# Attention's output kept with dims on partitions, packed through DRAM for the output matmuls, with the sums inverted apart

## The edit

The "o" entry goes. The copied output of a unit, 17 rows for each of the 4 heads, is stored to DRAM by the SyncE queue. From there the 64 value rows are read back into `units`, two units to 128 partitions, and the sums are read as 128 x 32 numbers, which VectorE inverts. The inverses are stored to DRAM and read back, each head's row spread over 16 partitions, and GpSimd multiplies one pair of units at a time, 128 x 1024. The output matmuls then take their stationary operand from `units`, and the stage has no gather, transposes or copies. The last unit's inversion and the last pair's multiplication lie in the output stage; its second batch (tile 8 and on) waits for them.

```diff
-OUT_AT = 6
+INVERT_AT = 12
+PACKED = GH * SEQ // P
...
+def pack_sums(sp, scratch, spread, units, unit, pair, parity, loaded):
+    heads = scratch[3][bass.ds(unit, 1), :, :, :]
+    values = heads[:, :, 0:HD, :].rearrange("a j d t -> (a j) d t")
+    sums = heads[:, :, HD:VW, :].rearrange("a j o (n w) -> (a j) (o n) w", w=PACKED)
+    sp.dma_start(spread[:, SEQ:SEQ + PACKED], sums).then_inc(loaded, 16)
+    sp.dma_start(pair_columns(units, pair, pair_rows(parity)), values).then_inc(loaded, 16)
+def invert_sums(nc, spread, ready):
+    nc.vector.reciprocal(spread[:, SEQ + PACKED:], spread[:, SEQ:SEQ + PACKED]).then_inc(ready, 1)
+def store_inverse(sp, scratch, spread, unit, stored):
+    rows = scratch[4][bass.ds(unit, 1), :, :].rearrange("a j (n w) -> (a j n) w", w=PACKED)
+    sp.dma_start(rows, spread[:, SEQ + PACKED:]).then_inc(stored, 16)
+def spread_inverse(sp, scratch, spread, unit, parity, loaded):
+    rows = scratch[4][bass.ds(unit, 1), :, :].rearrange("a j t -> (a j) t").unsqueeze(1).broadcast_to([GH, HD, SEQ])
+    sp.dma_start(spread[pair_rows(parity), 0:SEQ], rows).then_inc(loaded, 16)
+def scale_out(pool, spread, units, pair, scaled):
+    at = pair_columns(units, pair, slice(0, P))
+    pool.tensor_tensor(at, at, spread[:, 0:SEQ], ALU.mult).then_inc(scaled, 1)
...
@@ attend, SyncE
+            def store(v):
+                sp.wait_ge(out_copied, 2 * v + 2)
+                for j in range(GH):
+                    sp.dma_start(out_rows[bass.ds(v, 1), j, :, :].rearrange("a r t -> (a r) t"), sums[32 * j:32 * j + VW, :]).then_inc(out_stored, 16)
+            def pack(v, pair, parity):
+                sp.wait_ge(out_stored, 64 * (v + 1))
+                sp.wait_ge(v_staged, 2 * pair + 2)
+                pack_sums(sp, scratch, spread, units, v, pair, parity, sums_loaded)
+            def finish(v, pair, parity):
+                sp.wait_ge(inverse_ready, v + 1)
+                store_inverse(sp, scratch, spread, v, inverse_stored)
+                sp.wait_ge(inverse_stored, 16 * (v + 1))
+                if parity == 0:
+                    sp.wait_ge(spread_free, pair + 1)
+                spread_inverse(sp, scratch, spread, v, parity, inverse_spread)
...
+                for i in range(2 * SETS):
+                    load(six * 2 * SETS + SETS + i, i % SETS)
+                    store(six * 2 * SETS + i)
+                    pack(six * 2 * SETS + i, six * SETS + i // 2, i % 2)
+                    shift(six * 2 * SETS + 2 + i, (2 + i) % SETS)
+                    finish(six * 2 * SETS + i, six * SETS + i // 2, i % 2)
@@ attend, GpSimd
+                for i in range(2 * SETS):
+                    mask(six * 2 * SETS + 2 + i, (2 + i) * NS)
+                    stage(six * 2 * SETS + 4 + i, (4 + i) % SETS)
+                    if i % 2:
+                        scale(six * SETS + i // 2)
@@ attend, TensorE
-            def out_turn(v, banks):
-                pe.wait_ge(out_copied, 2 * v)
-                for qt in range(TPB):
-                    mm = nc.tensor.transpose(banks[:, qt // 4, qt % 4 * P:(qt % 4 + 1) * P], sums[:, qt * P:(qt + 1) * P], k.ident[:, :])
-                mm.then_inc(out_turned, 1)
@@ attend, VectorE
-                nc.vector.reciprocal(by, rows[:, :, HD]).then_inc(recip_done, 1)
-                nc.vector.tensor_tensor(dst, rows[:, :, 0:HD], by.unsqueeze(2).broadcast_to([P, GH * TPB, HD]), ALU.mult).then_inc(out_scaled, 1)
+            def invert(v):
+                dve.wait_ge(sums_loaded, 32 * (v + 1))
+                if not first(v):
+                    dve.wait_ge(inverse_stored, 16 * v)
+                invert_sums(nc, spread, inverse_ready)
...
+                    elif i == INVERT_AT and not first(v):
+                        invert(v - 1)
@@ output
+            pack_sums(sp, scratch, spread, units, UNITS - 1, UNITS // 2 - 1, 1, sums_loaded)
+            sp.wait_ge(inverse_ready, 1)
+            store_inverse(sp, scratch, spread, UNITS - 1, inverse_stored)
+            sp.wait_ge(inverse_stored, 16)
+            spread_inverse(sp, scratch, spread, UNITS - 1, 1, inverse_spread)
+            if gptq:
                 gptq["load"](sp)
...
             if gptq:
                 gptq["gather_first"](pool)
+                scale_last()
...
+            for n in range(NT):
+                b, tile = divmod(n, TPB)
+                if n == TPB:
+                    pe.wait_ge(last_scaled, 1)
+                tail_free(pe, tail, "normalized", n // TPC, n % TPC)
+                for kt in range(KT):
+                    turned = units[:, 2 * (b * KT + kt):2 * (b * KT + kt) + 2, :].rearrange("p a n -> p (a n)")
+                    mm = nc.tensor.matmul(tail["banks"][n % tail["depth"]][:, :], turned[:, tile * P:(tile + 1) * P], w["o"][:, kt, :],
+                                          start=(kt == 0), stop=(kt == KT - 1))
+                mm.then_inc(tail["y_ready"], 1)
```

More of the change, by code:

```diff
@@ L476, in placed, with pair_columns, pair_rows, attend @@
     return out
-def attend(k, layer, kv_heads, scratch, units):
+def pair_columns(units, pair, rows):
+    return units[rows, bass.ds(2 * pair, 2), :].rearrange("p a n -> p (a n)")[:, 0:SEQ]
+def pair_rows(unit):
+    return slice(unit % 2 * HR, (unit % 2 + 1) * HR)
+def pack_sums(sp, scratch, spread, units, unit, pair, parity, loaded):
[15 more added lines that the diff above has]
+    pool.tensor_tensor(at, at, spread[:, 0:SEQ], ALU.mult).then_inc(scaled, 1)
+def attend(k, layer, kv_heads, scratch, units, spread):
     nc = k.nc
@@ L483, in attend @@
     KP = max(1, GV // 2)
-    q_parts, k_parts, shift_rows = scratch
+    q_parts, k_parts, shift_rows, out_rows, inverse_rows = scratch
     HP = HD * GH
@@ L505, in attend, with entries @@
         split_chain, max_ready, shift_stored = sem("split_chain"), sem("max_ready"), sem("shift_stored")
-        out_copied, out_turned, recip_done, out_scaled = sem("out_copied"), sem("out_turned"), sem("recip_done"), sem("out_scaled")
+        out_copied, out_stored, sums_loaded, inverse_ready = sem("out_copied"), sem("out_stored"), sem("sums_loaded"), sem("inverse_ready")
+        inverse_stored, inverse_spread, spread_passed, spread_free = sem("inverse_stored"), sem("inverse_spread"), sem("spread_passed"), sem("spread_free")
         ring, out_bank = k.banks[0:RING], k.bank[6:8]
         LOADS = 4 * SLOTS * 16
-        def entries(v, outputs):
+        def entries(v):
             out = []
@@ L518, in entries @@
                     out.append(("q", (i + LEAD) % NQ, ahead - v))
-                if outputs and i == OUT_AT:
-                    out.append(("o", 0, -1))
             return out
         HEAD = [("q", i % NQ, i // NQ + 1) for i in range(NQ + LEAD)]
-        NORMAL, FIRST = entries(1, True), entries(0, False)
+        NORMAL = entries(0)
         def start_of(v):
-            return len(HEAD) if v == 0 else len(HEAD) + len(FIRST) + (v - 1) * len(NORMAL)
+            return len(HEAD) + v * len(NORMAL) if v < UNITS - 1 else start_of(UNITS - 2) + len(entries(UNITS - 2))
         block = ctx.enter_context(nc.Block())
@@ L572, in _ @@
             shift(1, 1)
[L573 to L576, removed]
-            load(UNITS - 1, (UNITS - 1) % SETS)
-            shift(UNITS - 2, (UNITS - 2) % SETS)
-            shift(UNITS - 1, (UNITS - 1) % SETS)
+            with sp.Fori(0, (UNITS - 4) // (2 * SETS)) as six:
+                for i in range(2 * SETS):
[4 more added lines that the diff above has]
+                    finish(six * 2 * SETS + i, six * SETS + i // 2, i % 2)
+            load(UNITS - 1, (UNITS - 1) % SETS)
+            for v in range(UNITS - 4, UNITS - 1):
+                store(v)
+                pack(v, v // 2, v % 2)
+                if v + 2 < UNITS:
+                    shift(v + 2, (v + 2) % SETS)
+                finish(v, v // 2, v % 2)
+            store(UNITS - 1)
+            sp.wait_ge(out_stored, 64 * UNITS)
+            sp.wait_ge(sums_loaded, 32 * (UNITS - 1))
+            sp.wait_ge(inverse_spread, 16 * (UNITS - 1))
         @block.gpsimd
@@ L601, in mask, with scale @@
                                                pattern=[[0, 2], [1, P]], channel_multiplier=-1).then_inc(diagonals_masked, 1)
+            def scale(pair):
+                pool.wait_ge(sums_loaded, 64 * (pair + 1))
+                pool.wait_ge(inverse_spread, 32 * (pair + 1))
+                pool.sem_inc(spread_passed, 1)
+                scale_out(pool, spread, units, pair, spread_free)
+            pool.sem_inc(spread_free, 1)
             for u in range(2):
                 stage(u, u)
[L605 to L611, removed]
-                mask(v, v * NS)
-                if v + 2 < UNITS:
-                    stage(v + 2, (v + 2) % SETS)
+            for v in range(2):
+                mask(v, v * NS)
+                stage(v + 2, (v + 2) % SETS)
+            with pool.Fori(0, (UNITS - 4) // (2 * SETS)) as six:
+                for i in range(2 * SETS):
[3 more added lines that the diff above has]
```

(87 more changed lines are left out.)

8 lines of the change are left out of this document (1 added, 7 removed).

## The program it belongs to

```python
def attention(x, Wq, Wk, Wv, Wo):
    q, k, v = rope(heads(x @ Wq)), rope(heads(x @ Wk)), heads(x @ Wv)
    scores = einsum('bkgqd,bkmd->bkgqm', q, k) / sqrt(16)      # causal: -inf above the diagonal
    out = einsum('bkgqm,bkmd->bkgqd', softmax(scores), v)
    return merge_heads(out) @ Wo

x = x + layernorm(attention(layernorm(x)))
x = x + layernorm(ffn(layernorm(x)))        # both lines once for each layer
```

## Where the time went without the edit

| what | value |
|---|---|
| median of 3 runs | 2142.94 us |
| the profiled execution | 2133.0 us, span 2131.1 us |
| TensorE matmuls (PE) busy | 1811.3 us, 85% |
| VectorE (DVE) busy | 1275.6 us, 60% |
| ScalarE (ACT) busy | 816.3 us, 38% |
| GpSimd (POOL) busy | 459.4 us, 22% |
| DMA moved | 111.15 MB, mean 52 GB/s |

### Its profile

One profiled execution on the slowest core, in us unless ns is written; L12 is line 12 of the kernel. 1 busy time (PEld: TensorE's weight loads), 2 busy tenths in 40 slices (PEclk: granted clock), 3 DMA queues, 4 the chain that ended last, 5 costly groups with the idle time before them and its releaser, 6 DMA issues. The chain is left out here.

```text
span 2131.1 us, 31454 instructions
## 1 busy us (share of the span) xinstructions
PE 1811.3 (85%) x9072; PEld 818.2 (38%) x9072; DVE 1275.6 (60%) x3614; ACT 816.3 (38%) x1022; POOL 459.4 (22%) x837
## 2 busy tenths in 40 slices
PE   6948888888889897999388788888885999999998
PEld 3523333333334454444133333333342444444443
DVE  5678988898844554555789887888369321011101
ACT  2105665565674343110056665666732211111000
POOL 3312222121221212333022122212255420000000
PEclk9968999999999898999589999999987999999999
DMA  8243322321300000223544434434052210000000
GB/s 289 112 90 48 48 40 33 47 47 25 46 3 0 1 0 30 98 89 119 61 61 63 58 38 61 62 43 52 2 156 77 72 35 20 0 20 0 20 0 20
DMA packets 57848, 111.15 MB, mean 52 GB/s; under 512 B 19687, under 2 KB 20727, under 8 KB 57224
## 3 DMA queue, kind: packets, MB, share of 16 engines
q1 hardware_dynamic: 54104, 98.81, 23.4%
q0 software_dynamic: 2048, 9.51, 1.5%
q10 hardware_dynamic: 1584, 1.57, 0.2%
HBM read 77.36 MB, written 32.51 MB: 52 GB/s over the span
## 5 line engine op out<-in xcount | busy, mean ns | idle before, releaser
L748 ACT ACTIVATE att_probs<-banks 128x1024 f32<-128x1024 f32 x576 | 573.5, 1025 | 448.2 <-PE banks L653 447.1
L793 DVE CUSTOM_DVE_ANT_0 banks<-banks,mask_q 128x128 f32<-128x128 f32 (+3 forms) x1024 | 468.6, 525 | 43.0 <-PE banks L642 34.2
L642 PE MATMUL banks<-att_k_stack,att_q_stack 48*128 48x512 f32 (+3 forms) x1536 | 291.9, 420 | 136.6 <-ACT att_probs L748 65.2
L600 POOL TENSOR_SCALAR_AFFINE_SELECT att_probs<-att_probs 128x256 f32<-128x256 f32 x512 | 199.8, 409 | 814.8 <-ACT att_probs L748 807.5
L790 DVE TENSOR_REDUCE att_chunk_max<-banks 128x2 f32<-128x1024 f32 x256 | 311.9, 1224 | 82.1 <-PE banks L642 60.1
L653 PE MATMUL banks<-att_q_stack,att_k_stack 50*128 50x512 f32 (+3 forms) x1536 | 292.9, 424 | 73.5 <-DVE att_chunk_max L793 54.1
L675 PE MATMUL banks<-att_probs,att_v_unit 128*17 128x512 f32 (+3 forms) x3072 | 316.6, 508 | 7.0 <-POOL att_probs L600 3.4
L1404 PE MATMUL banks<-ffn_xT,w_gate_up 128*128 128x512 f32 (+1 forms) x704 | 304.7, 595 | 0.7 <-ACT ffn_xT L225 0.7
L653 PEld LDWEIGHTS banks<-att_q_stack,att_k_stack 50*128 50x128 f32 x1536 | 134.3, 194 | 350.8 <-DVE att_chunk_max L793 174.9
L642 PEld LDWEIGHTS banks<-att_k_stack,att_q_stack 48*128 48x128 f32 x1536 | 149.4, 203 | 225.1 <-ACT att_probs L748 107.6
L1404 PEld LDWEIGHTS banks<-ffn_xT,w_gate_up 128*128 128x128 f32 (+1 forms) x704 | 132.6, 189 | 171.7 <-issue 170.7
(11 more groups left out here) (118 smaller groups left out, 1410.4 us busy)
## 6 DMA issues: line engine op xcount, KB each, us to landing
att_q_stack<-q_parts SPq DMA_DIRECT2D x192, 128.0 KB, 4.8
q_parts<-proj_parts SPq DMA_DIRECT2D x32, 512.0 KB, 2.8
att_k_stack<-k_parts SPq DMA_DIRECT2D x96, 128.0 KB, 6.8
k_parts<-proj_parts SPq DMA_DIRECT2D x20, 512.0 KB, 2.7
att_k_stack<-k_parts SPq DMA_DIRECT2D x96, 64.0 KB, 4.4
gate_up_room<-in_qweight_gu SPq DMA_DIRECT2D x8, 688.0 KB
x<-in_x SPq DMA_DIRECT2D x4, 1024.0 KB, 12.1
out<-x SPq DMA_DIRECT2D x16, 256.0 KB, 2.0
```

The costliest lines, as they stand in the source:

```text
L600: pool.affine_select(out=block, in_=block, compare_op=ALU.is_ge, fill=0.0, base=0, pattern=[[0, 2], [1, P]], channel_multiplier=-1).then_i ...
L642: mm = nc.tensor.matmul(banks[:, e, at:at + b - a], q_stack[slot][rows, p, qt * P:(qt + 1) * P], k_stack[slot][rows, p % KP, a:b], start=T ...
L748: nc.scalar.activation(probs[(c * NS + s) % PROB_SETS][p][:, :, :], ring[(begin + pos) % RING][:, :, :], ACT.Exp, scale=1 / HD ** 0.5).the ...
L793: r = nc.vector.tensor_tensor_reduce(out=banks[:, e, at:at + b - a], in0=banks[:, e, at:at + b - a], in1=k.mask_q[:, 512 - b + a:], scale= ...
```

## On the chip

Change in run time: +14.2%.

The changed kernel takes 2440.4 us (median of 4 runs, 2437.6 to 2459.51) against 2142.18 us for the kernel before: a ratio of 1.1419, with a 95% interval of 1.1353 to 1.1484. It is 14% slower. Each ratio is taken over the fast runs of both kernels alone, so it need not be the quotient of the medians beside it.

A forecast was written before the change was run, and what follows sets the result against it. TensorE and VectorE bind attention together, each waiting for the other through three banks. Gains of 42 us in attention and 7 us in layer 0's output stage, less 5 us in layer 1, gave 44 us: 2099 us, range 2075 to 2130.

The forecast's parts named there:

- 42 + 7 - 5 us: Whole kernel: 42 us gained in attention, 7 us in layer 0's output stage, 5 us lost in layer 1's; 44 us gained.
- The way to a slower kernel that I named: DMA queue: round trips make next unit's queries and keys 2 us late in 32 units, 64 us lost, about 2163 us.
- The gain of the entry that went: Attention: the "o" entry costs a unit 1.04 to 1.97 us; 1.3 us net taken, 42 us for 32 units.
- 7 us gained in layer 0: Output stage, layer 0: without transposes, tiles every 3.45 us instead of 3.87 us, 0.4 us for each of 16 tiles.
- 5 us lost: Output stage, layer 1: unpacking on VectorE and GpSimd sets the end, weight loads queue behind last round trips; no gain.
- The GpSimd multiplication: Attention: 128 x 1024 takes 3.3 us for each pair of units and hides, GpSimd being busy only 22 us in 100.
- The new reciprocal: VectorE in attention: also 128 x 32, it gives back 0.35 us of the unit's gain.

## Looking back

### Why the prediction was wrong

The prediction was 2099 us, 44 us gained, with 2130 us as the top of its range. The changed kernel took 2440.4 us.

**The main cause.** The stores of attention's output take 17 rows each, and a DMA of 17 rows ran on one engine of sixteen: while the four stores of a unit ran alone, the DMA share was 0.06. They move 68 rows of 4 KB in 14.0 us, about 20 GB/s (worked out: 278,528 bytes over 14.0 us). In nearly every unit VectorE then stood at the new reciprocal, 307.9 us in 31 times. It uses the stored sums alone, but its semaphore counts the read of the values too, and that read landed last; a semaphore for the sums alone was not tried. Of these, 197.9 us in 27 times fall in the score loop, and there no bank of the ring came free, so TensorE and ScalarE stood behind it. With 32 rows for each store, 1.9 times the bytes, the kernel took 2234.17 us instead of 2440.4 us; with 31 rows it took 2719.8 us (one run). From the first of the four stores to the read behind them, 17, 32 and 31 rows took 14.0, 5.9 and 23.0 us. The Trainium skill, page "DMA: Bandwidth & Descriptors", section "Why a DMA increments its semaphore by 16 and not by 1", says that a DMA gets the largest number of engines, up to 16, that divides the slowest dimension of both sides. For 17 and 31 rows that is one and for 32 rows sixteen; the DMA shares agree, 0.06 to 0.07 with 17 and 31 rows and 0.98 with 32, and so do the three times. By the same rule the read of the values, whose slowest dimension is 4, gets four engines, and the DMA share of 0.22 to 0.25 during it agrees.

**The step that failed: the round trip was priced by its bytes, and its duration at nothing.** The prediction counted 0.8 MB more for each unit against queues 46% busy, and the sum of 42 + 7 - 5 us has no term for the time that the store, the read and the way back take in attention. Bytes were not the cost. What had to be laid out was the chain in time, against a unit of attention that took 29.2 us before (34 us once in three units): in one unit of layer 1 the SyncE queue spent 16.2 us from the stores to the read, 7.8 us until the values had landed, about 4 us until the read of the inverses was issued, and 12.3 us in waiting for the other engines and issuing the next loads, 40.2 us in all. The longest link, a 68-row store on one engine, could not be read from the rows quoted ahead of the prediction, which show no DMA.

**The way to a slower kernel that I named was not the one.** It was that loads of queries and keys land 2 us late for the traffic, giving 2163 us, and the range ended at 2130 us. In the changed kernel the loads landed nearly as before (queries 5.2 us against 4.8, keys of layer 1 7.0 against 6.8, of layer 0 5.0 against 4.4), and TensorE waited for keys no longer than before (40.9 us in total against 41.5). The engines waited for the store and for the read behind it.

**The gain of the entry that went: 42 us expected, 8 us measured.** This is a second step that failed. The transposes cost TensorE 1.12 us, the two VectorE operations 1.04 us and a wait for a bank 0.85 us, and the prediction took 1.3 us net for each of 32 units. With the entry and the whole round trip out, attention took 478.2 and 472.2 us against 478.1 and 480.1 us before. The step took busy time of two engines that are each busy for 82 to 84 us in 100 as time on the path. Their other waits grew by about as much (TensorE's for the exponentials from 30.7 to 43.4 us in the same 400 us, VectorE's for the query scores from 25.9 to 38.4 us), and the granted clock was 0.93 instead of 0.96. Which of these took how much was not separated.

**The output stages: right in direction, too hopeful.** I expected 7 us gained in layer 0, from tiles of 3.45 us. With attention's round trip left out the tiles followed each other every 3.63 us (58.15 us for 16) instead of every 3.87 us, and the stage went from 74.7 to 70.1 us, 4.6 us gained. The row of before already showed 3.60 us for the eight matmuls alone, so 3.45 us had no reason behind it. In the changed kernel the stage took 75.8 us. There TensorE also stood 15.5 us before its first output matmul while the last unit's stores landed, which falls into attention's time here, and then the tails wait for GpSimd until the last pair is multiplied (ScalarE waited up to 42.1 us for its first tail in layer 1). In layer 1 I expected 5 us lost, and 11.0 us were; 7.8 us of loss (108.1 to 115.9 us) remained with attention's round trip left out. With that left out, then, the three terms came to about 8 + 5 - 8 = 5 us and not to 44.

**What held.** The GpSimd multiplication hid inside attention: it took 2.36 us for a pair, less than the 3.3 us that I worked out, and the value matmuls' waits for GpSimd's masks stayed small (2.7 us in total, 3.4 before). The new reciprocal cost 0.35 us, as said.

**The clock made it worse.** In the second attention the granted clock was 0.78, against 0.95 before, and the trace shows 0.50 (1.2 GHz) after TensorE had stood for some us behind VectorE. So part of the lost time is slower matmuls after each stand: the value matmuls took 596 ns in the mean against 508 ns, and over both attentions TensorE was busy 886.9 us against 799.0 us, although 256 transposes were gone. With the stores spread over 16 engines, the clock of layer 0's attention came back from 0.76 to 0.89 with 32 rows and to 0.94 with 16. How much shorter the attentions would be at the old clock was not measured.

**What stays open.** With 16-row stores and a 64-row read the kernel still takes 2214.29 us, 3.6% over the kernel before. Its traced execution is 57.8 us longer than that of the kernel before, 45.1 us of it in layer 1's attention. Leaving the round trip out takes all of it away, and a later inversion none. The trace shows the stores waiting behind the loads (12.8 us against 6.1 us to the next read), but stores put ahead of the loads were not tried. It also shows the loads landing later (queries 6.5 us against 4.8, keys of layer 1 8.0 against 6.8), and 29 us more of VectorE idle in front of its row maxima with no wait named (48.4 us in 6 times against 19.3 us); TensorE's waits for these maxima grew from 11.2 to 42.2 us. With the round trip left out VectorE's idle time there is back at 17.2 us. So they come with the added work or its traffic, and in size they could be half of what is left; by which way they come is not shown.

### What to carry to other kernels

Read the row count of every DMA before its bytes: four stores of 17 rows took 14.0 us, of 32 rows 5.9 us and of 31 rows 23.0 us. Padding each store to 32 rows won 206 us here, and storing 16 rows at a time, with a wider read, 226 us. Look at the DMA share of the window in which a transfer runs, where 0.06 is one engine. A round trip through DRAM that an in-order engine waits for is priced as a chain against the period of the loop, every link with its queue, and not as bytes. Where two engines wait for each other all the time, the busy time taken off them can be worth far less than its sum, here 8 us and not 42; a run with the piece left out measures it.

### What the hardware showed that I had not expected

A transfer's time can fall by more than half when it is made larger: four stores of 32 rows (512 KB) were done 5.9 us after the first was issued, four of 17 rows (272 KB) after 14.0 us. One row fewer, 31 rows (496 KB), took 23.0 us.

DMAs on one queue wait behind those issued just before: 16-row stores let the next read go after 6.1 us when the loads had landed and after 12.8 us right behind them; at the end of an attention, with no loads ahead, it was 3.7 us. The Trainium skill says, on the page "DMA: Bandwidth & Descriptors", section "Queues, rings and completion order", that each DMA engine consumes a queue's descriptors in ring order; these two times agree.

VectorE also had idle times in the score loop that the profile puts to no wait, the longest 9.8 us with 16-row stores and 3.8 us before, 48.4 and 19.3 us in total over 6 times each, three in each attention. What it waited for there was not found out.
